# Causal mask on GpSimd, and value matmuls in blocks of two steps, in a transformer block kernel

**Trace summary.** One profiled execution on the slowest core, in us unless ns is written; L12 is line 12 of the kernel. 1 busy time (PEld: TensorE's weight loads), 2 busy tenths in 40 slices (PEclk: granted clock), 3 DMA queues, 4 the chain that ended last, 5 costly groups with the idle time before them and its releaser, 6 DMA issues.

```text
span 1359.4 us, 27297 instructions
## 1 busy us (share of the span) xinstructions
PE 1299.2 (96%) x8036; PEld 657.4 (48%) x8036; DVE 1106.9 (81%) x2677; ACT 813.8 (60%) x1761; POOL 226.9 (17%) x314
## 2 busy tenths in 40 slices
PE   6799999999997999989999999999999999999998
PEld 4577777777774333333333333343333333334337
DVE  7979998989887799678878878988878887898603
ACT  2454454444442766766766676676666666666782
POOL 4634344444440000000000000000000000000002
PEclk9999999999998999999999999999999999999999
DMA  6022221211110700710340070070042026000003
GB/s 220 12 56 43 59 59 44 51 36 35 36 36 20 90 2 2 84 14 2 45 54 2 6 95 2 2 94 5 3 64 36 2 28 71 3 2 2 1 1 124
DMA packets 74492, 52.47 MB, mean 39 GB/s; under 512 B 54398, under 2 KB 68502, under 8 KB 74350
## 3 DMA queue, kind: packets, MB, share of 16 engines
q1 hardware_dynamic: 74350, 50.69, 21.7%
HBM read 33.51 MB, written 16.78 MB: 37 GB/s over the span
## 4 chain that ended last, share of the span: by engine, by line
PE 82%; DVE 8%; DMA 4%; issue 3%; ACT 2%; POOL 1%; SPq 0%; DVEq 0%; ACTq 0%; POOLq 0%
PE bank L862 18%; PE bank L814 17%; PE bank L843 15%; PE bank L691 10%; PE bank L723 6%; DMA arena<-neg_rows 4%; PE bank L684 4%; PE bank L925 2%; PE bank L676 2%; DVE chunk_max L1244 2%; PE bank L846 2%; PE bank L717 1%; ACT arena L1075 1%; DVE bank L1249 1%; PE bank L831 1%
## 5 line engine op out<-in xcount | busy, mean ns | idle before, releaser
L1075 ACT ACTIVATE arena<-bank 128x512 f32<-128x512 f32 (+3 forms) x1280 | 590.9, 543 | 269.2 <-PE bank L843 146.7
L1244 DVE TENSOR_REDUCE chunk_max<-bank 128x1 f32<-128x512 f32 x768 | 504.3, 685 | 70.3 <-PE bank L814 64.8
L814 PE MATMUL bank<-arena 99*128 99x512 bf16 (+3 forms) x1212 | 424.7, 355 | 8.8 <-DVE chunk_max L1249 5.7
L843 PE MATMUL bank<-arena 102*128 102x512 bf16 (+3 forms) x1280 | 409.4, 351 | 17.0 <-DMA arena<-neg_rows 10.7
L862 PE MATMUL bank<-arena 128*32 128x512 f32 (+3 forms) x2560 | 303.5, 546 | 1.6 <-ACT o_t L1085 1.5
L814 PEld LDWEIGHTS bank<-arena 99*128 99x128 bf16 x1212 | 115.7, 97 | 330.8 <-DVE chunk_max L1244 161.8
L1249 DVE CUSTOM_DVE_ANT_0 bank<-bank,mask_row 128x128 f32<-128x128 f32 (+3 forms) x512 | 249.5, 496 | 26.4 <-PE bank L814 22.6
L843 PEld LDWEIGHTS bank<-arena 102*128 102x128 bf16 x1280 | 124.9, 98 | 108.6 <-ACT arena L1075 37.5
L547 POOL CAST neg_parts<-neg_max 128x16 bf16<-128x16 f32 x32 | 9.5, 297 | 823.5 <-DVE neg_max L1263 823.5
L846 PE MATMUL bank<-mask_col,ident_b 128*128 128x128 bf16 x512 | 105.1, 221 | 0.0
L723 PE MATMUL bank<-wd_t,arena 128*128 128x256 f32 x384 | 91.2, 385 | 0.9 <-ACT arena L1021 0.9
(11 more groups left out here) (126 smaller groups left out, 1290.9 us busy)
## 6 DMA issues: line engine op xcount, KB each, us to landing
arena<-qk_scratch SPq DMA_DIRECT2D x84, 256.0 KB
qk_scratch<-arena SPq DMA_DIRECT2D x96, 128.0 KB, 2.2
out_dram<-x_all SPq DMA_DIRECT2D x8, 512.0 KB, 2.9
arena<-qk_scratch SPq DMA_DIRECT2D x48, 64.0 KB, 3.0
x_all<-in_L_attn_x_dram SPq DMA_DIRECT2D x1, 2304.0 KB, 14.5
x_all<-in_L_attn_x_dram SPq DMA_DIRECT2D x1, 1536.0 KB, 10.0
arena<-neg_rows SPq DMA_DIRECT2D x96, 4.0 KB
arena<-alibi_dram SPq DMA_DIRECT2D x8, 96.0 KB
```

What stands on the lines that cost most here:

```text
L814: nc.tensor.matmul(ring_ps[slot][:, 0:keys], q_t[i][0:ROWS_MAX, h, t * P:(t + 1) * P], k_t[i][0:ROWS_MAX, h, c * GROUP:c * GROUP + keys], ...
L843: last = nc.tensor.matmul(score_ps[h][:, off:GROUP], k_t[i][0:ROWS_EXP, h, kb * P:(kb + 1) * P], q_t[i][0:ROWS_EXP, h, g * GROUP + off:(g ...
L1075: nc.scalar.activation(probs[step % 2][:, h, off:GROUP], score_ps[h][:, off:GROUP], ACT.Exp).then_inc(exped, 1)
L1244: V.tensor_reduce(dst, scores[:, 0:keys], AX.X, ALU.max).then_inc(taken, 1)
```

**Old kernel.**

- time, median of 3: 1359.58 us (1358.35 to 1362.14)
- the profiled execution: 1361.15 us, span 1359.4 us
- busy, share of the span: TensorE (PE): 1299.2 us, 96%
- VectorE (DVE): 1106.9 us, 81%
- ScalarE (ACT): 813.8 us, 60%
- GpSimd (POOL): 226.9 us, 17%
- chain that ended last: PE 82%, DVE 8%, DMA 4%, issue 3%, ACT 2%, POOL 1%

**Computes.**

```python
s = jnp.einsum('bhqd,bhkd->bhqk', q, k) / math.sqrt(DH)
alibi = slopes[:, None, None] * (i - j)
mask = jnp.triu(jnp.full((T, T), -jnp.inf, dtype=jnp.float32), 1)
s = s + alibi[None] + mask
p = jax.nn.softmax(s, axis=-1)
o = jnp.einsum('bhqk,bhkd->bhqd', p, v).transpose(0, 2, 1, 3).reshape(B, T, E)
```

**Change tried.** The mask matmuls on TensorE go; GpSimd instead sets the masked probs of the four heads to zero after the exps of a diagonal step. Values are no longer weighed in their own step: at the end of each even plan step those of the two steps before are done in one block, the last two of a unit at the end of step 0 of the next. `probs` gets four buffers instead of two, the new ones in the memory of weights that the first stage is done with. The copy and the turn of a finished group's heads come one step later, and the load of the next unit follows the load of the maxima of query group 2.

```diff
+DIAGONAL = [i for i, (g, kb) in enumerate(STEPS) if kb >= TPG * g]
+NDIAG = len(DIAGONAL)
+PROB_BUFFERS = 4
+LOAD_AFTER = ("neg", 0, 2)
...
-    turns = {LAST_STEP[g] + 2: ("heads", 0, g) for g in range(GROUPS - 1)}
+    turns = {LAST_STEP[g] + 3: ("heads", 0, g) for g in range(GROUPS - 1)}
     if not first:
-        turns[1] = ("heads", -1, GROUPS - 1)
+        turns[2] = ("heads", -1, GROUPS - 1)
...
         probs = [take(HPU * GROUP).rearrange("p (h n) -> p h n", h=HPU) for _ in range(2)]
+        probs += [w[:, 0:HPU * GROUP].rearrange("p (h n) -> p h n", h=HPU) for w in (w_gate_up, w_rest)]
...
             def unit(n, k, i, plan, load):
-                if load:
-
-                    if not isinstance(n, int):
-                        sp.wait_ge(valued, n * NSTEP)
-                    load_unit(k + 1 if i else k, 1 - i)
                 for j, (kind, ahead, what) in enumerate(flat(plan)):
                     if kind == "neg":
                         load_neg((i + ahead) % 2, what, ring_start(n) + j)
+                    if load and (kind, ahead, what) == LOAD_AFTER:
+
+                        if not isinstance(n, int):
+                            sp.wait_ge(valued, n * NSTEP)
+                        load_unit(k + 1 if i else k, 1 - i)
...
+            def mask_probs(n, step):
+
+                g, kb = STEPS[step]
+                off = P * (kb - TPG * g)
+                pool.wait_ge(exped, (n * NSTEP + step + 1) * HPU)
+                carry_wait(n)
+                square = probs[step % PROB_BUFFERS][:, :, off:off + P]
+                nc.gpsimd.affine_select(out=square, in_=square, compare_op=ALU.is_ge, fill=0.0, base=0,
+                                        pattern=[[0, HPU], [1, P]], channel_multiplier=-1).then_inc(masked, 1)
+
             def unit(n, plan):
-                for kind, ahead, what in flat(plan):
-                    if kind == "max" and what in GROUP_END:
-                        split_neg(n + ahead, GROUP_END.index(what))
+                for step, at in enumerate(plan):
+                    if step in DIAGONAL:
+                        mask_probs(n, step)
+                    for kind, ahead, what in at:
+                        if kind == "max" and what in GROUP_END:
+                            split_neg(n + ahead, GROUP_END.index(what))
...
                 last = nc.tensor.matmul(score_ps[h][:, off:GROUP], k_t[i][0:ROWS_EXP, h, kb * P:(kb + 1) * P],
-                                        q_t[i][0:ROWS_EXP, h, g * GROUP + off:(g + 1) * GROUP], start=True, stop=kb < TPG * g)
-                if kb >= TPG * g:
-                    last = nc.tensor.matmul(score_ps[h][:, off:off + P], ident_b[:], mask_col[:], start=False, stop=True)
+                                        q_t[i][0:ROWS_EXP, h, g * GROUP + off:(g + 1) * GROUP], start=True, stop=True)
                 last.then_inc(scored, 1)
...
-                pe.wait_ge(exped, (n * NSTEP + step + 1) * HPU)
+                if kb >= TPG * g:
+
+                    pe.wait_ge(masked, n * NDIAG + DIAGONAL.index(step) + 1)
+                else:
+                    pe.wait_ge(exped, (n * NSTEP + step + 1) * HPU)
...
-            def unit(n, k, i, plan, last):
+            def unit(n, k, i, plan, last, carry=True):
...
                     for h in range(HPU + 1):
-                        if h == HPU:
-                            weigh_values(n, i, step)
+                        if h == HPU and step % 2 == 0:
+                            for old in (step - 2, step - 1):
+                                if old >= 0:
+                                    weigh_values(n, i, old)
+                                elif carry:
+                                    weigh_values(n - 1, 1 - i, old + NSTEP)
+                        elif h == HPU:
+                            pass
                         elif step + 1 < NSTEP:
                             scores(n, i, step + 1, h)
...
             unit(UNITS - 1, UNITS // 2 - 1, 1, PLAN_LAST, True)
+            for step in (NSTEP - 2, NSTEP - 1):
+                weigh_values(UNITS - 1, 1, step)
...
             def unit(n, k, i, plan, before, following):
                 for step, (g, kb) in enumerate(STEPS):
                     exps(n, step)
-                    if kb == 0 and g > 0:
+                    if kb == 1 and g > 0:
                         copy_heads(n, g - 1, plan)
-                    if step == 0 and before is not None:
+                    if step == 1 and before is not None:
                         copy_heads(n - 1, GROUPS - 1, before)
```

More of the change, by code:

```diff
@@ L196, in block_kernel @@
         v_all = sb("v_all", [P, TILES * E])
-        wqk_t = sb("wqk_t", [P, EC, 2 * E])
-        wv_t = sb("wv_t", [P, EC, E])
+        w_gate_up, w_rest = sb("w_gate_up", [P, 2 * EC * HIDDEN]), sb("w_rest", [P, (3 * EC + HC) * E])
+        wg_t, wu_t = (w_gate_up[:, j * EC * HIDDEN:(j + 1) * EC * HIDDEN].rearrange("p (c n) -> p c n", c=EC) for j in range(2))
+        wqk_t = w_rest[:, 0:2 * EC * E].rearrange("p (c n) -> p c n", c=EC)
+        wv_t = w_rest[:, 2 * EC * E:3 * EC * E].rearrange("p (c n) -> p c n", c=EC)
+        wd_t = w_rest[:, 3 * EC * E:(3 * EC + HC) * E].rearrange("p (c n) -> p c n", c=HC)
         wp_t = sb("wp_t", [P, EC, E])
-        wg_t = sb("wg_t", [P, EC, HIDDEN])
-        wu_t = sb("wu_t", [P, EC, HIDDEN])
-        wd_t = sb("wd_t", [P, HC, E])
         ident = sb("ident", [P, P])
@@ L205, in block_kernel @@
         mask_row = sb("mask_row", [P, GROUP])
-        mask_col = sb("mask_col", [P, P], BF16)
         stats = sb("stats", [P, TILES, 6])
@@ L313, in block_kernel @@
         neg_step, neg_loaded = sem("neg_step"), [sem(f"neg_loaded{g}") for g in range(GROUPS)]
-        scored, exped, valued = sem("scored"), sem("exped"), sem("valued")
+        scored, exped, masked, valued = sem("scored"), sem("exped"), sem("masked"), sem("valued")
         o_copied, o_recip = sem("o_copied"), sem("o_recip")
@@ L480, in _ @@
             nc.gpsimd.memset(mask_row[:], 0.0).then_inc(const_step, 1)
-            nc.gpsimd.memset(mask_col[:], 0.0).then_inc(const_step, 1)
-            pool.wait_ge(const_step, 4)
+            pool.wait_ge(const_step, 3)
             for t in (ident, ident_b):
@@ L489, in _ @@
                                     pattern=[[-1, P]], channel_multiplier=1).then_inc(consts, 1)
-            nc.gpsimd.affine_select(out=mask_col[:], in_=mask_col[:], compare_op=ALU.is_ge, fill=MASKED, base=0,
-                                    pattern=[[1, P]], channel_multiplier=-1).then_inc(consts, 1)
             def x_chain(s, i, step):
@@ L613, in next_bank @@
                 return bank[:, n % 8, :]
-            pe.wait_ge(consts, 4)
+            pe.wait_ge(consts, 3)
             pe.wait_ge(lora_in, 16 * 10)
@@ L859, in weigh_values @@
                     pe.wait_ge(o_copied, n * GROUPS + g)
-                pe.wait_ge(exped, (n * NSTEP + step + 1) * HPU)
+                if kb >= TPG * g:
+                    pe.wait_ge(masked, n * NDIAG + DIAGONAL.index(step) + 1)
+                else:
+                    pe.wait_ge(exped, (n * NSTEP + step + 1) * HPU)
                 for h in range(HPU):
-                    last = nc.tensor.matmul(val_ps[h * VW:(h + 1) * VW, off:GROUP], v_u[i][:, kb, h, :], probs[step % 2][:, h, off:GROUP],
+                    last = nc.tensor.matmul(val_ps[h * VW:(h + 1) * VW, off:GROUP], v_u[i][:, kb, h, :], probs[step % PROB_BUFFERS][:, h, off:GROUP],
                                             start=kb == 0, stop=kb == TPG * (g + 1) - 1, skip_group_check=True)
                 last.then_inc(valued, 1)
-            def unit(n, k, i, plan, last):
+            def unit(n, k, i, plan, last, carry=True):
                 j = 0
@@ L902, in _ @@
                 scores(0, 0, 0, h)
-            unit(0, 0, 0, PLAN_FIRST, False)
+            unit(0, 0, 0, PLAN_FIRST, False, carry=False)
             with pe.Fori(0, UNITS // 2 - 1) as k:
@@ L1074, in exps @@
                     act.wait_ge(scored, (n * NSTEP + step) * HPU + h + 1)
-                    nc.scalar.activation(probs[step % 2][:, h, off:GROUP], score_ps[h][:, off:GROUP], ACT.Exp).then_inc(exped, 1)
+                    nc.scalar.activation(probs[step % PROB_BUFFERS][:, h, off:GROUP], score_ps[h][:, off:GROUP], ACT.Exp).then_inc(exped, 1)
             def copy_heads(n, g, plan):
@@ L1298, in tile_step @@
                         rest_of_qk(s + 1, 1 - i)
-            dve.wait_ge(consts, 4)
+            dve.wait_ge(consts, 3)
             layernorm(0)
```

**Forecast.** The prediction took TensorE to bound the kernel. Mask matmuls (28 us), switches (37) and neg-row waits (10.7) summed to 76 us; after VectorE's starving about 44 us was kept, giving 1316 us, range 1290 to 1344.

**Effect.** The kernel now needs 1.7% more time.

The changed kernel takes 1383.53 us (median of 4, 1381.58 to 1387.17) against 1360.86 us before (median of 4, 1358.35 to 1363.92): a ratio of 1.0169, 95% interval 1.0138 to 1.0200. It is slower by some 23 us, where 1316 us was forecast. The granted clock is not the reason: its mean over the profiled execution is 0.990, against 0.987 before.

What follows compares the result with a forecast made beforehand.

Steps and rivals of the forecast that it cites:

- TensorE bounds the kernel: In a typical 104 us of the attention stage TensorE is busy 101.50 us, VectorE 87.07 and ScalarE 72.57.
- 28 us of mask matmuls leave the path: On TensorE, 512 mask multiplications, each starting 0.06 us before the matmul behind it, go: about 28 us.
- A switch between score and value matmuls saved per pair: On TensorE, 160 of 320 switches between score and value matmuls go, at 0.23 us each: about 37 us.
- TensorE's waits for the rows of negated maxima: Loading the next unit's queries and keys after the third neg-row load removes waits on those rows: 10.7 us.
- The mask on GpSimd might slow VectorE: In the attention stage, GpSimd's mask selections slow VectorE; one of two ways to a slower end, no separate size.
- the rival: GpSimd's selections slow VectorE, or starving recurs at all 160 pairs (1395 us); chance of slower 0.10.
- VectorE starves 0.7 us per full-width pair: Two value blocks in a row fill no ring bank for about 2 us; most switch and part mask saving returned.
- 76 us: Full sum of TensorE savings from mask multiplications, switches and neg-row waits, which the prediction said would not arrive.
- The slower end that the prediction did name: Starving of 0.7 us at each of 160 pairs, ring never refilling: 112 us against 76 saved, 1395 us; slower 0.10.
- Values two steps behind have their exps ready: In the attention stage, value blocks done two steps behind find their exps ready; no separate size given.

**Why the prediction was wrong.**

It said faster, 1316 us (1290 to 1344); it is slower, 1383.53 us.

**The main cause of the outcome: doing the value work of two steps in every second step starves VectorE of ring banks (the three banks of scores that TensorE fills and VectorE takes row maxima from), and TensorE then waits for VectorE to catch up.** With the pairing alone undone (every step ends with the value block of the step before it; mask, buffers and load as in the change) the kernel takes 1338.89 us, 45 us less. With VectorE reading half of each bank and the pairs kept it takes 1291.92 us, 92 us less, while the same halving is worth 39 us without the pairs and 22 us in the kernel before.

- *TensorE bounds the kernel.* Mostly true of the kernel before (82% of the chain that ended last, VectorE 8%), less so of the changed one (72%, VectorE 17%). The page of before was read as if its bound would hold still.
- *28 us of mask matmuls leave the path.* The size is about right: one takes 0.06 us from start to start in the trace of the kernel before, 512 of them 31 us. They left TensorE, but with pairs most of that was not on the path: with pairs kept and the mask put back on TensorE the kernel takes 1388.11 us, 4.6 more, which is not clear of the intervals.
- *A switch between score and value matmuls saved per pair is 0.23 us, 37 us in all.* The price holds on TensorE: a pair takes 1.86 us from its start to the next matmul, against 2 x 1.00 for two single blocks, and the matmul ahead of a block holds TensorE 0.09 us longer. The total did not arrive even with VectorE out of the way: with its reading halved, pairs take 1291.92 us and single blocks 1299.40, 7.5 apart with overlapping intervals. In the long full-width stretch two steps then take 5.55 us with pairs and 5.90 without; with VectorE as it is they take 6.23 and 6.10.
- *TensorE's waits for the rows of negated maxima, 10.7 us, go when the next unit's load comes after them.* None is left in the changed kernel's trace. What this was worth by itself was not run.
- *The mask on GpSimd might slow VectorE* (part of the rival). It does not: its selections take 637 ns each and VectorE's 512-column maxima 684 ns against 685 before. The Trainium skill, in "SBUF — State Buffer", section "Summary: rules for kernel authors", says that the second of two such operations to issue blocks until the first ends if VectorE is in a 2-port mode, or has two SBUF inputs while GpSimd reads SBUF. VectorE's maxima here read their scores from PSUM, and the 684 ns agree in that no blocking shows.
- *VectorE starves 0.7 us per full-width pair, and this returns most of the switch saving there and part of the mask saving, 32 of 76 us.* This is the step that failed. The mechanism was named and its size was about right for one gap (0.68 to 1.12 us behind the full-width pairs from 630 to 665 us in the trace after), but the sum was wrong. By it the pairing still won a few us, 37 less 32; alone it costs 45. The rest of the change, put at 39 us, wins 22 to 24. VectorE's 87 us were taken to fit into 95, as busy as 95 us of 104. In five windows of 104 us from 604 to 1124 us it is busy 85.4, 81.6, 85.2, 82.3 and 86.9 us with pairs, and 90.6, 86.0, 90.7, 87.8 and 90.9 without. It comes to 95 in none, and with pairs it is less busy in every one: what it loses in a gap it does not make up. The starving was no deduction from a saving on TensorE: in the units where the ring runs, VectorE's supply set the pace, and much of the 76 us of TensorE time became slack. The slower end that the prediction did name, 112 us of starving against 76 saved, has the mechanism but overstates it: 1395 us against 1383.53.
- *Values two steps behind have their exps ready.* True, but ScalarE loses by the pairs as well, which the sum left out. At the end of the last unit no ring work is left. There two steps with a pair take 1321.38 - 1316.66 = 4.72 us in the changed kernel:

```profile
1316.66 2.94 PE L857 MATMUL bank<-arena 102*128 102x512 bf16 x8
1317.09 2.06 ACT L1099 ACTIVATE w_gate_up<-bank 128x512 f32<-128x512 f32 x4 [0.70 <-PE bank L857]
...
1319.53 1.92 PE L878 MATMUL bank<-arena 128*32 128x512 f32 x16
1321.38 2.94 PE L857 MATMUL bank<-arena 102*128 102x512 bf16 x8
```

and two steps 2 x 1.96 = 3.92 us in the one with the pairing undone:

```profile
1279.05 1.04 PE L857 MATMUL bank<-arena 102*128 102x512 bf16 x4
1280.01 1.07 PE L878 MATMUL bank<-w_gate_up,arena 128*32 128x512 f32 x8
1281.01 1.04 PE L857 MATMUL bank<-arena 102*128 102x512 bf16 x4
```

Scores have one bank per head, so during a pair ScalarE gets none to take the exp of; it sits idle for 0.70 us ahead of its next exp. A pair costs 0.8 us there, and this stays with VectorE's reading halved, since that kernel too runs its last pairs at 4.72 us: from its first exp to the end of the program the last unit then takes 134.4 us with pairs and 129.9 without, so some 4.5 of the 45 us that pairs cost remain when VectorE is out of the way.

The Trainium skill, in "TensorEngine Tiling (Array Packing)", section "PSUM Bottleneck", says that tiling speeds TensorE up but not the emptying of PSUM, which may become the bottleneck. The value blocks here run as four column tiles before and after the change, so no run here shows what tiling itself does. This case's trace agrees only in that the emptying of PSUM can be what limits, here by the order of the work: TensorE's waits for VectorE to empty ring banks were 5.3 us before and 31.0 after.

**What to carry to other kernels.**

When TensorE feeds other engines through a small ring, the order of its work is their supply. Before grouping work that feeds nobody, compare the longest stretch without a filled bank with the time in which the consumer empties the ring (here about 2.2 us from the end of one ring matmul to the end of the next, against three banks at 0.6 us or so), and check that the ring is full again before the next stretch. Shortening the stretch is not enough if the grouped work stays in every second step: with the two blocks parted inside the even step the kernel still took 1380.26 us. And where a second engine is nearly as busy as the first (here 87 us of 104 against 101.5), ask what it has left before a saving on the first is counted in full. Making the consumer artificially lighter in both versions shows which of the two limits each version.

**What the runs showed that was not expected.**

- Halving what VectorE reads is worth 21.7 us (1360.86 to 1339.12) even in the kernel before, where TensorE's waits for VectorE came to only 5.3 us from 480 to 1305 us. The table of waits alone would have put it too low; the chain that ended last, with 8% of the span on VectorE, at least showed that VectorE holds the program up there.
- Without the pairs VectorE is still a limit: halving what it reads is worth 39 us there (1338.89 to 1299.40), more than in the kernel before.
- The mask on GpSimd, values one step behind and the later load are together worth 22 to 24 us without pairs, less than the 39 us that TensorE's mask matmuls and its waits for negated rows were put at; which part falls short was not separated.
